# One preparing phase in place of four, and the 125-partition transfers split into 112 and 13

**Trace summary.** One profiled execution on the slowest core, in us unless ns is written; L12 is line 12 of the kernel. 1 busy time (PEld: TensorE's weight loads), 2 busy tenths in 40 slices (PEclk: granted clock), 3 DMA queues, 4 the chain that ended last, 5 costly groups with the idle time before them and its releaser, 6 DMA issues. The chain is left out here.

```text
span 6978.4 us, 116671 instructions
## 1 busy us (share of the span) xinstructions
PE 5356.7 (77%) x22570; PEld 3985.8 (57%) x22571; DVE 3881.0 (56%) x11957; ACT 2028.8 (29%) x4762; POOL 3875.5 (56%) x3584
## 2 busy tenths in 40 slices
PE   0367889789986999889957979777777447778897
PEld 0256777577775777678845758544444223334556
DVE  3364555455553555444444434677777477777563
ACT  0144444444453444533312321222222110000221
POOL 0354777377773777367731000677777328888542
PEclk9888999899998999999988999788888669999998
DMA  4353666356653666356631002799999625553001
GB/s 140 68 109 75 112 117 113 71 107 113 114 101 78 110 118 113 67 100 111 102 101 64 0 11 71 241 313 316 313 311 315 163 65 166 166 164 97 7 0 41
DMA packets 500044, 866.16 MB, mean 124 GB/s; under 512 B 71357, under 2 KB 346196, under 8 KB 499016
## 3 DMA queue, kind: packets, MB, share of 16 engines
q0 software_dynamic: 222912, 450.13, 31.3%
q1 hardware_dynamic: 277032, 414.86, 18.8%
HBM read 579.51 MB, written 285.27 MB: 124 GB/s over the span
## 5 line engine op out<-in xcount | busy, mean ns | idle before, releaser
L2019 POOL DMA_INDIRECT scores_rows<-kv_d,scores_idx x848 | 828.6, 977 | 906.0 <-ACT scores_idx L1201 648.8
L1450 POOL DMA_INDIRECT edge_sums<-both_e_comb,both_e_sidx x600 | 957.7, 1596 | 309.5 <-issue 156.7
L2069 PE MATMUL scores_qe_ps<-Q,scores_hotT 125*128 x1696 | 723.6, 518 | 274.9 <-DVE scores_prod L2082 233.9
L1436 POOL DMA_INDIRECT both_e_rows<-xn_d,both_e_didx x600 | 603.6, 1006 | 525.8 <-DVE both_e_didx L1399 289.2
L1243 POOL TENSOR_TENSOR sum_wr<-sum_rows,MK_SC 128x264 f32<-128x264 f32 x848 | 601.6, 720 | 305.4 <-DMA sum_rows<-v_steps_d 213.1
L1256 PE MATMUL sum_sums_ps<-sum_wr,sum_hot 128*125 128x264 f32 x1696 | 551.3, 423 | 158.4 <-POOL sum_wr L1243 96.9
L2069 PEld LDWEIGHTS scores_qe_ps<-Q,scores_hotT 125*128 125x128 f32 x1696 | 326.5, 240 | 478.3 <-issue 459.5
L816 PE MATMUL both_hid_ps<-both_hbT,m_W 128*128 128x250 f32 x2400 | 569.3, 380 | 6.7 <-ACT both_hbT L724 6.6
L838 PE MATMUL both_ff_ps<-m_W,both_gelu 128*125 128x256 f32 x2400 | 567.3, 379 | 0.4
L1478 PE MATMUL both_e_bank_ps<-both_e_rows,both_e_same 128*128 128x257 f32 x1200 | 382.0, 400 | 175.4 <-ACT both_e_comb L1489 172.5
L1256 PEld LDWEIGHTS sum_sums_ps<-sum_wr,sum_hot 128*125 128x125 f32 x1696 | 252.0, 186 | 457.6 <-POOL sum_wr L1243 362.0
(11 more groups left out here) (624 smaller groups left out, 10659.9 us busy)
## 6 DMA issues: line engine op xcount, KB each, us to landing
v_steps_d<-scores_rows SPq DMA_DIRECT2D x212, 528.0 KB
sum_rows<-v_steps_d SPq DMA_DIRECT2D x212, 528.0 KB, 3.5
both_e_srow<-src_tiles SPq DMA_DIRECT2D x75, 512.0 KB, 3.9
both_qin<-q_d SPq DMA_DIRECT2D x75, 250.0 KB
q_d<-both_q SPq DMA_DIRECT2D x75, 250.0 KB
scores_rows<-kv_d,scores_idx POOLq DMA_INDIRECT x848, 5.8
edge_sums<-e_zero POOLq DMA_DIRECT2D x8, 1606.2 KB, 26.2
kv_d<-proj_kv SPq DMA_DIRECT2D x25, 507.8 KB
```

What stands on the lines that cost most here:

```text
L1436: pool.indirect_dma_start(self.rows[:, u, 0:D], None, self.G["xn_d"], bass.IndirectOffsetOnAxis(ap=self.didx[:, b, u:u + 1], axis=0)).then ...
L1450: pool.indirect_dma_start(self.acc[u % REPLICAS], bass.IndirectOffsetOnAxis(ap=self.sidx[:, b, u:u + 1], axis=0), self.comb[:, u % self.sl ...
L2019: pool.indirect_dma_start(rows[:, u, :], None, kv_d, bass.IndirectOffsetOnAxis(ap=idx[:, u // 4, u % 4:u % 4 + 1], axis=0)).then_inc(ring[ ...
L2069: pe.matmul(qe[:, u % 4, 0:D], hotT[:, u % 2, :], tile_of(Q, n[u % 4]), start=True, stop=True).then_inc(s["q_ps"], 1)
```

**Old kernel.**

| what | before |
|---|---|
| time, median of three runs | 6980.25 us (6977.64 to 6984.86) |
| the profiled execution | 6980.07 us, span of the trace 6978.4 us |
| PE, DVE, ACT, POOL busy, share of the span | 77%, 56%, 29%, 56% |
| mean granted TensorE clock | 0.915 of full speed |
| first DMA issue of the mixer (end of the preparing phases) | 271.42 us |
| first and last part of the graph stage with transfers | 3528 us to about 3770 us |

**Computes.**

```python
NODES, EDGES, D = 6250, 100000, 256
def _layernorm(x): ...                       # over the last axis
edge_index = jnp.stack([src, dst])
xn = _layernorm(x, axis=-1)
# graph layer: agg = segment_sum(xn[nbr], dst); mean = agg / max(count, 1)
#              xn @ W1.T + b1 + mean @ W2.T + b2
# mixer: four layers of linear attention and feed forward, on xn alone
x = x + _L0_gnn_ref(xn, W1, b1, W2, b2, edge_index) + _L0_mix_ref(xn[None], ...)[0]
x = x + _L0_ffn_ref(_layernorm(x, axis=-1)[None], ...)[0]
xn = _layernorm(x, axis=-1)
x = x + _L1_gnn_ref(xn, src, dst, ...) + _L1_mix_ref(xn[None], ...)[0]
x = x + _L1_ffn_ref(_layernorm(x, axis=-1)[None], ...)[0]
```

**Patch.** The four phases between the constants and the mixer (load, `finish_stats`, `normalise_x`, `schedule`) and the `finish_stats` ahead of the mixer become one phase, `prelude`. In it X is loaded in five chunks of ten tiles behind the edge rows; VectorE takes the statistics of a chunk and its mean and deviation, ScalarE normalises the chunk with ten activations, SyncE stores it to xn, and VectorE takes the statistics of the normalised chunk, while the edge tables are built between the chunks. Each count of the table is one instruction with an accumulator in place of a compare and a reduce. Loads of X, stores of xn and the loads of the graph stage are issued as two transfers, of partitions 0 to 111 and 112 to 124. The sums are cleared by two transfers from a row of zeros, issued last on SyncE's queue, and GpSimd waits for them only before its first scatter in the mixer. The diff, cut to its core:

```diff
@@ -107,11 +107,7 @@
         )
         G["ring"] = [G["semaphore"](f"ring_{n}") for n in range(RING)]
         constants(nc, G)
-        load_x(nc, G)
-        finish_stats(nc, G, "stats0")
         edges = EdgeSums(nc, G)
-        with edges.zeros(nc) as edges.zero:
-            normalise_x(nc, G, edges)
         with ExitStack() as steps:
             def step(n, shape, dtype=F32):
                 return steps.enter_context(nc.sbuf_tensor(n, shape, dtype))
...
@@ -120,7 +116,7 @@
                      gathered=G["semaphore"]("sched_gathered"))
             with nc.sbuf_tensor("src_all", [EP, GTILES], F32) as T["src_all"], \
                     nc.sbuf_tensor("dst_all", [EP, GTILES], I32) as T["dst_all"]:
-                schedule(nc, G, T)
+                prelude(nc, G, T, edges)
                 edges.T = T
                 mixer0(nc, G, edges)
             graph0_dense(nc, G, edges)
...
@@ -347,7 +288,6 @@
                  W1=keep("W1", [128, HALVES, FF]), W2=keep("W2", [128, FF // 128, D]),
                  cols=keep("cols", [128, 8, HALVES]), b1=keep("b1", [128, FF // 128]),
                  bo=keep("bo", [TP, D]), b2=keep("b2", [TP, D]))
-        finish_stats(nc, G, "mstats")
         mixer0_rounds(nc, G, M, edges, "first", 0, False, True, EDGES_FIRST, 0)
         done = PAIRS * EDGES_FIRST
...
 REPLICAS = 2
 ACC_ROWS = NODES + 150
 
 
-def schedule(nc, G, T):
-
-
-
...
+
+
+    A, ident, X = G["A"], G["ident"], G["X"]
     srcp, dstp = G["dram"]("src_tiles", [GTILES, EP], I32), G["dram"]("dst_tiles", [ETILES, EP], I32)
     n_d, e_d = G["dram"]("step_node_d", [STEP_BLOCKS, 128], I32), G["dram"]("step_edge_d", [STEP_BLOCKS, 128], I32)
     G["dst_tiles"], G["src_tiles"], G["step_nodes"], G["step_edges"] = dstp, srcp, n_d, e_d
...
+                var=0, std=0, moved=0, norm=0, **{f"x{n}": 0 for n in range(LOADS)})
+    with phase(nc, "pre", sems) as (block, s, sb, ps):
         rows = {n: sb(n, [ROWS, ROW_TILES, EP], I32) for n in ("src", "dst")}
         got = {n: sb("got_" + n, [128, STEP_BLOCKS, EP], I32) for n in ("src", "dst")}
         gotf = {n: sb("gotf_" + n, [128, STEP_BLOCKS, EP]) for n in ("src", "dst")}
@@ -1040,19 +986,21 @@
...
-            sp.wait_ge(s["pad"], 2)
+            sp.wait_ge(s["pad"], 3)
...
+            for n in range(LOADS):
+                part = slice(n * CHUNK, (n + 1) * CHUNK)
+                for p in cuts:
+                    sp.dma_start(X[p, part, :], x_v[p, part, :]).then_inc(s[f"x{n}"], 16)
             sp.wait_ge(s["load"], 96)
             for n, table in (("src", srcp), ("dst", dstp)):
                 sp.dma_start(table[0:ETILES].rearrange("(k j) e -> j k e", j=ROWS), rows[n][:]).then_inc(s["table"], 16)
             sp.dma_start(srcp[ETILES:GTILES], tail[:]).then_inc(s["table"], 16)
-            sp.wait_ge(s["table"], 48)
+            for n in range(LOADS):
+                part = slice(n * CHUNK, (n + 1) * CHUNK)
+                sp.wait_ge(s["norm"], CHUNK * (n + 1))
+                for p in cuts:
+                    sp.dma_start(xn_v[p, part, :], X[p, part, :]).then_inc(edges.xn_saved, 16)
             sp.wait_ge(s["steps"], 1)
             for dst, src in ((n_d, nsi), (e_d, esi)):
-                sp.dma_start(dst.rearrange("k p -> p k"), src[:], allow_slow_non_contiguous=True).then_inc(s["table"], 16)
-            sp.wait_ge(s["table"], 80)
+                sp.dma_start(dst.rearrange("k p -> p k"), src[:], allow_slow_non_contiguous=True).then_inc(s["stepd"], 16)
+            for a in edges.acc:
+                sp.dma_start(a.rearrange("(p r) c -> p r c", p=128),
+                             G["zeros"][:].unsqueeze(1).to_broadcast([128, ACC_ROWS // 128, D + 1])).then_inc(edges.cleared, 16)
+            sp.wait_ge(s["stepd"], 32)
 
...
+            def statistics(n):
+                for q in range(n * CHUNK, (n + 1) * CHUNK):
+                    last = v.bn_stats(G["stats"][:, q, :], X[:, q, :])
+                return last
+
+            def roots(part, rstd, shift):
+
+                m0, s0, m1, s1 = (G["stats"][:, part, k] for k in (1, 2, 4, 5))
+                v.tensor_tensor(apart[:, part], m0, m1, ALU.subtract)
+                v.tensor_tensor(squares[:, part], s0, s1, ALU.add)
+                link(v.tensor_tensor(means[:, part], m0, m1, ALU.add))
+                v.tensor_tensor(apart[:, part], apart[:, part], apart[:, part], ALU.mult)
+                link(v.tensor_scalar(squares[:, part], squares[:, part], 1.0 / D, EPS, ALU.mult, ALU.add))
+                v.scalar_tensor_tensor(out=std[:, part], in0=apart[:, part], scalar=0.25, in1=squares[:, part],
+                                       op0=ALU.mult, op1=ALU.add).then_inc(s["var"], 1)
+                moved[0] += 1
+                v.wait_ge(s["std"], moved[0])
+                link(v.reciprocal(rstd[:, part], std[:, part]))
+                v.scalar_tensor_tensor(out=shift[:, part], in0=means[:, part], scalar=-0.5, in1=rstd[:, part],
+                                       op0=ALU.mult, op1=ALU.mult).then_inc(s["moved"], 1)
+
+            def first(n):
+                v.wait_ge(s[f"x{n}"], 32)
+                link(statistics(n))
+                roots(slice(n * CHUNK, (n + 1) * CHUNK), rstd0, shift0)
+
+            def second(n):
+                v.wait_ge(s["norm"], CHUNK * (n + 1))
+                return statistics(n)
...
-            link(d)
-            v.wait_ge(s["ps"], 3)
+            d.then_inc(s["diag"], 1)
+            first(0)
+            v.wait_ge(s["ps"], 1)
             link(v.tensor_copy(ends[:].rearrange("p (b c) -> p b c", b=2), endp[:, :, 0:ETILES // 2]))
             for k in range(STEP_BLOCKS):
-                link(v.tensor_scalar(less[:], ends[:], stf[:, k:k + 1], None, ALU.is_lt))
-                link(v.tensor_reduce(es[:, k:k + 1], less[:], X_AXIS, ALU.add))
+                d = v.scalar_tensor_tensor(out=less[:], in0=ends[:], scalar=stf[:, k:k + 1], in1=every[:],
+                                           op0=ALU.is_lt, op1=ALU.mult, accum_out=es[:, k:k + 1])
+                link(d)
             link(v.tensor_scalar(es[:], es[:], float(ETILES - 1), None, ALU.min))
             link(v.tensor_tensor(ns[:], stf[:], es[:], ALU.subtract))
             link(v.tensor_scalar(n125[:], ns[:], float(TP), None, ALU.mult))
             link(v.tensor_scalar(ns[:], ns[:], float(NT - 1), None, ALU.min))
             link(v.tensor_copy(esi[:], es[:]))
             v.tensor_copy(nsi[:], ns[:]).then_inc(s["steps"], 1)
+            v.wait_ge(s["ps"], 2)
+            v.tensor_copy(T["src_all"][:, 0:ETILES].rearrange("p (b c) -> p b c", b=2), plain[:, :, 0:ETILES // 2]
+                          ).then_inc(s["rowsf"], 1)
+            for n in range(1, LOADS):
+                first(n)
+                second(n - 1)
+            v.wait_ge(s["ps"], 3)
+            v.tensor_copy(T["dst_all"][:, 0:ETILES].rearrange("p (b c) -> p b c", b=2), plain[:, :, 0:ETILES // 2])
             v.wait_ge(gathered, 16 * 2 * STEP_BLOCKS)
             for k in range(STEP_BLOCKS):
                 v.tensor_copy(gotf["src"][:, k, :], got["src"][:, k, :])
                 d = v.tensor_scalar(gotf["dst"][:, k, :], got["dst"][:, k, :], n125[:, k:k + 1], None, ALU.subtract)
             d.then_inc(s["turned"], 1)
+            link(second(LOADS - 1))
+            roots(slice(0, NT), G["rstd"], G["shift"])
             v.wait_ge(s["turned"], 2)
...
+
+        @block.scalar
+        def _(act):
+            for n in range(LOADS):
+                part = slice(n * CHUNK, (n + 1) * CHUNK)
+                act.wait_ge(s["var"], n + 1)
+                act.activation(std[:, part], std[:, part], ACT.Sqrt).then_inc(s["std"], 1)
+                act.wait_ge(s["moved"], n + 1)
+                for q in range(n * CHUNK, (n + 1) * CHUNK):
+                    act.activation(X[:, q, :], X[:, q, :], ACT.Identity, bias=shift0[:, q:q + 1], scale=rstd0[:, q:q + 1]
+                                   ).then_inc(s["norm"], 1)
+            act.wait_ge(s["var"], LOADS + 1)
+            act.activation(std[:], std[:], ACT.Sqrt).then_inc(s["std"], 1)
 
         @block.tensor
         def _(pe):
@@ -1153,14 +1162,17 @@
                             mm = product(dst[:, lo // half, lo % half:lo % half + hi - lo], k, lo - k * ROWS, hi - k * ROWS)
                 mm.then_inc(s["ps"], 1)
 
-            for n, name in enumerate(("src", "dst")):
-                pe.wait_ge(s["v"], 1 + n)
+            def plainly(name):
                 columns(plain, lambda d, k, lo, hi: pe.matmul(d, rowsf[name][:, k, :], ident[0:ROWS, lo:hi],
                                                               start=True, stop=True))
-            pe.wait_ge(s["v"], 10)
-
+
+            pe.wait_ge(s["diag"], 1)
             columns(endp, lambda d, k, lo, hi: pe.matmul(d, G["ones"][0:ROWS, :], diag[:, k, lo:hi],
...
@@ -1457,8 +1450,12 @@
                 if not isinstance(p, int) or p + 1 < PAIRS:
                     self.gather(pool, p + 1, 1 - b, u)
```

(71 more changed lines are left out.)

**Forecast.** The prediction took 125-partition transfers to bound both the preparation and the graph stage. From 6980 us it took 140 for the preparation and 55 for the graph stage, giving 6785 us, range 6740 to 6840.

**After the run.** The edit saved 2.8% of the run time.

| what | before | after |
|---|---|---|
| time, median | 6980.95 us (6977.64 to 6984.86) | 6781.8 us (6778.21 to 6790.31) |
| ratio to before | 1 | 0.9716, interval 0.9699 to 0.9733 |
| span of the profiled execution | 6978.4 us | 6776.5 us |

The kernel is 2.8% faster; 6785 us was forecast. To see where the 202 us of the two spans come from, both traces are cut at the same three events: the mixer's first comparison of edge rows, the first load of the graph stage, and the first tile of the experts.

The account below looks back on a forecast made before the run.

Parts of the forecast that it names:

- A lone 125-partition transfer uses about a third of the DMA engines: Preparation and graph stage: whole transfers use about a third of the DMA engines; the 112-partition part was expected to use all.
- The rate forecast for the split loads: Preparation: loads split at 112 partitions run at 250 to 300 GB/s, so X takes some 23 us in place of 57.
- The graph stage falls from 8.63 to 6.3 us a pair, about 55 us: Graph stage: transfers three times as fast save 2.3 us on each of 25 pairs, about 55 us, first load included.
- the loop of issue, landing, mean and transpose: Graph stage: issuing eight DMAs, landing, mean and transpose take about 12.5 us for two pairs, 6.3 each.
- VectorE becomes the bound of the preparation, about 90 us: Preparation: statistics take 37 us, tables and small chains some 25; with waits VectorE ends about 90 us from the start.
- The clears need 45 us and hold the mixer's weights behind them; the mixer starts near 135 us: End of preparation: 13.1 MB of clears delay weights and edge rows on SyncE's queue; mixer starts near 135 us, not 90.
- the rate of the clears: End of preparation: the clears, 13.1 MB, were taken to run at 300 GB/s, needing some 45 us.
- The 140: Preparation: the saving forecast from the mixer starting near 135 us in place of 271, about 140 us.
- The mixer should only shift: Mixer: its 3,244 us should start earlier but keep their length.
- The way to the other side: Mixer: a lower granted clock throughout, 6% more on 3,244 us, costs 195 us, giving about 6985 us; chance of slower 0.02.

**Why the prediction was right.**

The kernel went from 6981 to 6782 us, where 6785 had been forecast, mainly because both stretches that the change touches were waiting for transfers of 125 partitions that used a third of the DMA engines, and the change splits these into transfers of 112 and 13 partitions. Joining the preparing phases added a smaller part. What the parts bring on their own was measured. With the old phases and only the split into 112 and 13 partitions the kernel is 130 us faster than before (ratio 0.9814); with the phases joined and no split it is 58 us faster (0.9917); with both, 198 us (0.9716). The main cause is the split. On its own it takes 65 us from the preparation and 68 from the graph stage; the joining on its own takes 60 from the preparation. That the total came within 4 us is luck: the preparation gave 117 us where 140 had been forecast, the graph stage 70 where 55 had been, and 14 us of the profiled difference lie in stretches for which nothing had been forecast.

**"A lone 125-partition transfer uses about a third of the DMA engines": right.** Before, such transfers ran at 107 to 119 GB/s at a DMA share of 0.34, whoever waited for them. After the split the loads of X were issued in 23 us in place of 43, with the engines full. Having several such transfers under way is not enough to fill the engines: in the graph stage before, four whole transfers a pair were issued, up to two pairs ahead, and the share still was 0.34. One more load of the kernel before bears on this. The last 109 rows of the edge list, a transfer of 109 partitions, ran almost alone from 203 to 205 us (the last two numbers are the DMA share and GB/s):

```profile
203.00:205.00 2.00, 0.00 (x0) 0.00 (x0) 0.00 (x0) 0.00 (x0) 0.00 (x0) 1.00 0.07 21
```

The Trainium skill, page "DMA: Bandwidth & Descriptors", section "Why a DMA increments its semaphore by 16 and not by 1", says that a copy issued by SyncE uses the largest number of engines up to 16 that divides the slowest dimension, those of size 1 left out, on both of its sides. By that rule 125 partitions get 5 engines, 112 get 16, 13 get 13 and 109, a prime number, gets 1. The shares of 0.34 and 0.07 agree with 5 and 1 of 16, which are 0.31 and 0.06. No run split the transfers at another place, as into 62 and 63, so the effect of the 112 was not separated from that of cutting a transfer in two.

The rate forecast for the split loads, 250 to 300 GB/s, was too high: from 15 to 38 us they moved 213 GB/s. At that rate X needs about 30 us (an estimate from its 6.4 MB) and not 23. It cost nothing, since VectorE, busy with the tables between the chunks, waited for X only 2.1 us.

**"The graph stage falls from 8.63 to 6.3 us a pair, about 55 us": right in kind, too small.** It measured 5.9 us a pair and 70 us for the stage, 247.1 to 176.9 us. With only its loads made whole again the kernel took 73 us more, at 118 GB/s and with 39 us of waiting in each 100. The term that was mis-sized is the loop of issue, landing, mean and transpose, reckoned at 12.5 us for two pairs: it takes 11.8, and the first pair's loads had landed 6.7 us after the first was issued, where it had been 11. The granted clock rose with the split, from 0.86 to 0.98; how much of the 0.4 us a pair beyond the forecast it gave was not measured.

**"VectorE becomes the bound of the preparation, about 90 us": right.** VectorE was busy 95% of the time from 25 to 75 us and ended at 83 us.

**"The clears need 45 us and hold the mixer's weights behind them; the mixer starts near 135 us": the wait was right, its size not.** The clears went out at 78 us, and the last landed about 160 us, 82 us later; the mixer's first comparison came at 163.5 us, so the preparation gave 117 us and not 140. The mis-sized term is the rate of the clears, taken as 300 GB/s. The clears of the kernel before had rows of 16 KB, and went beside the stores of xn, 244 GB/s together; the new ones, in rows of 1028 bytes, ran at about 190 GB/s with the engines full. At that rate 13.2 MB need about 69 us (an estimate). In the first 10 us of the 82, two small tables, written in elements of 4 bytes, were ahead of them, and with the engines full only 91 GB/s moved; later the mixer's weights went between. With five rows joined into one of 5140 bytes all clears had landed 48 us after the first went out, close to the 45 forecast, at 342 to 410 GB/s once the tables were gone. The first comparison came at 129.5 us, and the kernel took 6743.4 us, 45 us less. With twice as much to clear it took 66 us more, so all of the added clearing lies on the path. The diff waits for the clears only at the first scatter, but the mixer's weights and edge rows are behind them on one queue, and the mixer can't begin. No run put the weights ahead of the clears, or the clears on another queue, so what their order alone costs is not shown. The 140 itself also mixed two marks: it was counted from the mixer's first issue at 271 us, while its first comparison came at 280.9.

**"The mixer should only shift": as far as can be told.** From its first comparison to its last product of edge rows it took 11 us less in the profiled execution (3222.3 to 3211.2 us), but in six other profiled kernels with the same mixer the same stretch took 3216 to 3239 us. With such a spread 11 us can't be put down to the change. The way to the other side, a lower granted clock throughout, did not come: its mean was 0.915 before and 0.911 after.

**What to carry to other kernels.**

Look at the DMA share beside the GB/s wherever engines idle: a share that sits at a third while someone waits means that the transfer's shape may be the limit and not the bandwidth, and splitting off the odd partitions can pay without any other change (130 of 198 us here). Work that is issued last and waited for late is not hidden when what is needed at once comes behind it on the same queue (66 us more for twice the clears). Size a bulk transfer from a row of the profile with the same row length, not just the same bytes.

**What the runs showed of the hardware that was not expected.**

- Clearing DRAM in rows of 1028 bytes ran at about 190 GB/s with the DMA engines full, in rows of 5140 bytes at 342 to 410 GB/s. The stores of xn, in rows of 1024 bytes, reached 340 to 380 GB/s at their best, over a few microseconds. So the four bytes more, and the start addresses that come with them, may cost more than the shortness of a row; that was not separated.
- With 6400 rows in each of two clears of 6.4 MB, the issue of the first took 2.1 us, that of the second 31.4 us, and that of a load of 256 KB behind them 32.1 us. With 1280 rows in each they took 2.0, 2.1 and 14.8 us. So an issue can block while earlier transfers are not yet worked off; whether their rows or the time they need sets it was not separated.
- Ahead of the clears, two tables of 3.5 KB each, written in elements of 4 bytes, took 10.1 and 12.7 us to land. From 80 to 90 us the engines were full (share 1.12) and moved only 91 GB/s.
